# Local attention over six layers: one transfer writes each 32 tokens' values for both blocks that read them

**Profile.** One profiled execution on the slowest core, in us unless ns is written; L12 is line 12 of the kernel. 1 busy time (PEld: TensorE's weight loads), 2 busy tenths in 40 slices (PEclk: granted clock), 3 DMA queues, 4 the chain that ended last, 5 costly groups with the idle time before them and its releaser, 6 DMA issues.

```text
span 714.3 us, 18445 instructions; the slowest of 8 cores (699.1 to 714.3 us)
## 1 busy us (share of the span) xinstructions
PE 600.2 (84%) x7436; PEld 395.4 (55%) x7436; DVE 499.4 (70%) x1015; ACT 416.8 (58%) x817; POOL 331.2 (46%) x264
## 2 busy tenths in 40 slices
PE   5279798879999989965888988999898999898874
PEld 1144454535666666623566665666565666666663
DVE  5965444386774524545889887788887788899853
ACT  3322123259789922233677877677686777778740
POOL 1243211241220011055877777478578477776702
PEclk9599989999999999986999998999998999999976
DMA  8005000072211000052262163225125321211210
GB/s 266 38 2 217 1 0 1 0 203 75 60 27 35 2 1 0 1 167 54 51 198 52 51 180 86 61 58 193 43 51 171 102 61 51 50 46 47 54 47 11
DMA packets 18756, 50.23 MB, mean 70 GB/s; under 512 B 5680, under 2 KB 6704, under 8 KB 17520
## 3 DMA queue, kind: packets, MB, share of 16 engines
q1 hardware_dynamic: 17952, 34.62, 17.8%
q10 hardware_dynamic: 720, 14.44, 5.9%
HBM read 27.22 MB, written 0.20 MB: 38 GB/s over the span
## 4 chain that ended last, share of the span: by engine, by line
DVE 18%; PE 16%; SPq 10%; DMA 4%; issue 3%; ACT 3%; POOL 2%; DVEq 0%; POOLq 0%; ACTq 0%
PE banks L1738 6%; SPq L1690 5%; SPq L1692 5%; DMA lay_v_blocks<-lay_v 4%; DVE lay_qk L1940 4%; PE banks L1810 3%; DVE lay_squares L1928 3%; PE banks L1768 2%; DVE lay_qk L1924 2%; DVE lay_max L2002 2%; DVE lay_scores L2006 2%; DVE lay_qk L1934 2%; PE banks L1749 2%; PE banks L1791 1%; DVE lay_sum L2012 1%
## 5 line engine op out<-in xcount | busy, mean ns | idle before, releaser
L1738 PE MATMUL banks<-lay_weights,lay_xT 128*128 128x512 f32 x216 | 120.2, 644 | 2.1 <-ACT lay_xT L1838 2.1
L2071 POOL TENSOR_TENSOR lay_rnorm<-lay_norm,constants_sb 128x16 f32<-128x16 f32 x36 | 121.1, 3364 | 1.5
L2054 POOL TENSOR_TENSOR lay_turned<-lay_raw,lay_table 128x1024 f32<-128x1024 f32 x36 | 85.2, 2367 | 37.4 <-ACT lay_raw L1846 32.6
L100 POOL TENSOR_SCALAR norm_veps<-norm_moments 128x2 f32<-128x2 f32 x20 | 4.4, 222 | 144.2 <-DVE norm_moments L537 120.1
L1744 PE MATMUL banks<-constants_sb,lay_qk 128*128 128x128 f32 x288 | 46.9, 289 | 16.4 <-DVE lay_qk L1940 16.4
L1846 ACT ACTIVATE lay_raw<-banks 128x512 f32<-128x512 f32 x72 | 43.0, 598 | 23.2 <-PE banks L1738 19.7
L1940 DVE TENSOR_TENSOR lay_qk<-lay_qk,lay_rnorm 128x1024 f32<-128x1024 f32 x36 | 48.5, 1348 | 7.1 <-DVE lay_x_mlp L1962 3.6
L1810 PE MATMUL banks<-lay_probT,lay_v_blocks 64*64 64x32 f32 x2304 | 42.4, 224 | 12.9 <-DMA lay_v_blocks<-lay_v 11.3
L1744 PEld LDWEIGHTS banks<-constants_sb,lay_qk 128*128 128x128 f32 x288 | 35.4, 151 | 30.7 <-issue 20.6
L1810 PEld LDWEIGHTS banks<-lay_probT,lay_v_blocks 64*64 64x64 f32 x2304 | 38.9, 139 | 18.7 <-issue 11.9
L1177 DVE TENSOR_REDUCE att_max<-banks 128x1 f32<-128x384 f32 (+3 forms) x48 | 28.9, 602 | 28.8 <-PE banks L1050 27.4
(11 more groups left out here) (331 smaller groups left out, 1417.3 us busy)
## 6 DMA issues: line engine op xcount, KB each, us to landing
lay_v_blocks<-lay_v SPq DMA_DIRECT2D x276, 64.0 KB, 2.0
lay_weights<-layers ACTq DMA_DIRECT2D x5, 2820.0 KB, 11.8
weights_later_sb<-weights_later SPq DMA_DIRECT2D x1, 3787.5 KB, 13.0
lay_weights<-layers SPq DMA_DIRECT2D x1, 2820.0 KB, 13.5
weights_sb<-weights SPq DMA_DIRECT2D x1, 2636.5 KB, 14.5
att_queries<-att_rotated SPq DMA_DIRECT2D x28, 64.0 KB, 2.0
att_keys<-att_rotated SPq DMA_DIRECT2D x26, 64.0 KB, 2.0
early_sb<-early SPq DMA_DIRECT2D x1, 1592.0 KB, 18.8
```

The costliest lines, as they stand in the source:

```text
L1738: mm = e.matmul(out[:], lb.xT[:, at(n) * P:(at(n) + 1) * P], W(n, "qkv")[:, 512 * c:512 * (c + 1)], start=True, stop=True)
L2054: e.tensor_tensor(halves(lb.part[:, part_of[what]]), halves(lb.raw[:, part_of[what]])[:, :, ::-1], sin.unsqueeze(1).to_broadcast([P, H7, 2 ...
L2071: e.tensor_tensor(lb.rn[:, k, h], lb.norm2[:, k, h], half.to_broadcast([P, H7]), ALU.pow).then_inc(s[f"rnorm_ready_{what}"], 1)
```

**Old kernel.**

- time, median of 3 runs: 715.96 us (715.51 to 717.27)
- the profiled execution's own time: 716.33 us
- its span, slowest core (core 3): 714.3 us
- spans of the 8 cores: 699.1 to 714.3 us
- mean granted TensorE clock, die 0 / die 1: 0.945 / 0.950
- busy share PE / DVE / ACT / POOL, whole span: 84% / 70% / 58% / 46%
- layers stage on core 3: from about 310 us to the end

**Task.**

```python
def local_attention(q, k, v):
    b, h, n, d = q.shape
    w = WINDOW                                    # 32
    nw = n // w
    bq, bk, bv = (t.reshape(b, h, nw, w, d) for t in (q, k, v))
    def look(t):
        p = jnp.pad(t, ((0, 0), (0, 0), (1, 0), (0, 0), (0, 0)))
        return jnp.concatenate([p[:, :, :nw], p[:, :, 1:]], axis=3)
    bk2, bv2 = look(bk), look(bv)                 # 64 keys and values a block
    ...
    mask = (it < jb) | (it > jb + w) | (jb == -1)
    sim = jnp.einsum('bhwie,bhwje->bhwij', bq, bk2) * QK_SCALE
    sim = jnp.where(mask, -jnp.finfo(sim.dtype).max, sim)
    attn = jax.nn.softmax(sim, -1)
    out = jnp.einsum('bhwij,bhwje->bhwie', attn, bv2)
    return out.reshape(b, h, n, d)

for i in range(DEPTH):                            # 6
    x = attn_layer(shift_tokens(x), Wqkv[i], q_scale[i], k_scale[i], Wo[i]) + x
    x = ffn_layer(shift_tokens(x), ln_g[i], ln_b[i], W1[i], b1[i], W2[i], b2[i]) + x
```

**Change tried.** Each 32 tokens' values are written to the same partitions in their own block and in the next one, by one transfer whose source is read twice. Even blocks keep the order (before, own), odd blocks have (own, before): their score matmuls read the two halves of 32 keys in exchanged order, and the mask is exchanged with them. `lay_v_blocks` becomes one run of 12 blocks; the last has no next one. The 16, 18 or 14 transfers of a pass become 8. The wait for the pass before the previous one moves ahead of the first of them.

```diff
-        self.blocks = sbl("lay_v_blocks", [P, WT, BLOCKS7, H7 // 2, DK7])
+        self.blocks = sbl("lay_v_blocks", [P, WT * BLOCKS7, H7 // 2, DK7])
...
-    laid_by = (16, 16, 14)
...
-            count = (layer_of(n) + 1) * laid_by[at(n)]
+            count = (layer_of(n) + 1) * 2 * BLOCKS7
...
+                if n >= 2 and a < WT - 1:
+                    e.wait_ge(s["values_psum"], NU * (n - 2) + NU)
                 for r in range(2):
                     wait_read(e, ("v", r, n))
-                    v = lb.v[:, n % 2, 512 * r:512 * (r + 1)]
-                    own, before = slice(DK7 * r + WIN, DK7 * r + SPAN), slice(DK7 * r, DK7 * r + WIN)
                     for b in range(BLOCKS7):
-                        src = v[WIN * b:WIN * (b + 1)]
-                        e.dma_start(lb.blocks[own, a, b].rearrange("p h d -> p (h d)"), src).then_inc(s[f"laid{a}"], 16)
-                        if b < BLOCKS7 - 1:
-                            e.dma_start(lb.blocks[before, a, b + 1].rearrange("p h d -> p (h d)"), src).then_inc(s[f"laid{a}"], 16)
-                if a < WT - 1:
-                    if n >= 2:
-                        e.wait_ge(s["values_psum"], NU * (n - 2) + NU)
-                    for r in range(2):
-                        e.dma_start(lb.blocks[DK7 * r:DK7 * r + WIN, a + 1, 0].rearrange("p h d -> p (h d)"),
-                                    lb.v[P - WIN:, n % 2, 512 * r:512 * (r + 1)]).then_inc(s[f"laid{a}"], 16)
+                        o = DK7 * r + WIN * ((b + 1) % 2)
+                        k = BLOCKS7 * a + b
+                        readers = slice(k, min(k + 2, WT * BLOCKS7))
+                        src = lb.v[WIN * b:WIN * (b + 1), n % 2, 512 * r:512 * (r + 1)]
+                        e.dma_start(lb.blocks[o:o + WIN, readers].rearrange("p b h d -> p b (h d)"),
+                                    src.unsqueeze(1).to_broadcast([WIN, readers.stop - readers.start, 512])).then_inc(s[f"laid{a}"], 16)
...
-                            keys = at(n) * P + WIN * b
-                            mm = e.matmul(pair[WIN * b:WIN * (b + 1), odd, j * SPAN:(j + 1) * SPAN],
-                                          lb.qT[r, 4 * i + j, n % 2, WIN * b:WIN * (b + 1)], lb.kT[r, 4 * i + j, keys:keys + SPAN],
+                            keys = lb.kT[r, 4 * i + j, at(n) * P + WIN * b:at(n) * P + WIN * b + SPAN].rearrange("p (t k) -> p t k", t=2)
+                            mm = e.matmul(pair[WIN * b:WIN * (b + 1), odd, j * SPAN:(j + 1) * SPAN].rearrange("p (t k) -> p t k", t=2),
+                                          lb.qT[r, 4 * i + j, n % 2, WIN * b:WIN * (b + 1)], keys[:, ::-1] if b % 2 else keys,
                                           start=False, stop=True, skip_group_check=True)
...
-                                              lb.blocks[rows, at(n), b, block_place(h)[1]],
+                                              lb.blocks[rows, BLOCKS7 * at(n) + b, block_place(h)[1]],
...
-            e.memset(lb.blocks[:, 0, 0], 0.0).then_inc(s["first_zeroed"], 1)
+            e.memset(lb.blocks[:, 0], 0.0).then_inc(s["first_zeroed"], 1)
...
+    swapped = ((np.arange(P) // WIN % 2)[:, None] * WIN + np.arange(SPAN)[None]) % SPAN
-    addl("band_masks", np.concatenate([np.where(nothing_before, MASKED, band), band], 1))
+    addl("band_masks", np.concatenate([np.take_along_axis(m, swapped, 1) for m in (np.where(nothing_before, MASKED, band), band)], 1))
```

**Outcome.** Run time went down by 1.4%.

| | before | after |
|---|---|---|
| time, median | 716.31 us (4 runs, 715.51 to 717.27) | 705.93 us (4 runs, 703.37 to 708.01) |
| ratio | | 0.9857, 95% interval 0.9828 to 0.9886 |
| spans of the 8 cores in the profile | 699.1 to 714.3 us | 700.6 to 706.1 us |
| their mean | 706.6 us | 702.5 us |
| stage of the layers, first to last of the 18 passes, by core | 336.3 to 349.3 us, mean 342.3 | 335.3 to 336.1 us, mean 335.7 |

What follows compares the result with a forecast made beforehand. The prediction took TensorE as busiest engine, VectorE close behind, with TensorE waiting 11.3 us for SyncE's serial transfers. All waits should go, about 60%, 7 us, counting at the end: 709 us, range 702.5 to 715.

Steps and rivals of the forecast that it cites:

- The 18 transfers of a pass that are named ahead: SyncE's handing out of values in the layers' passes: 14 to 18 transfers a pass, one after the other, 0.575 us each.
- The sum: Values' transfers in a pass of 16: 16 × 0.575 + 2.0 = 11.2 us until the last has landed.
- issuing costs about the same whatever the size: SyncE's transfers: issue cost hardly hangs on bytes; the load of x took 0.416 us for 256 KB.
- the values 4.6 us earlier: Values' transfers: with eight a pass needs 8 × 0.575 + 2.0 = 6.6 us, 4.6 us less.
- all 11.3 us of TensorE's waits for these transfers go: TensorE's 9 waits for the values: longest 2.2 us, so all 11.3 us should go.
- the exchanged halves of the keys cost the matmuls nothing: Score matmuls, 2,304 of 64 columns, mean 229 ns: exchanged halves leave as many columns; the mask is exchanged beforehand.
- about 60%, 7 us, reach the end: Whole kernel: of the 11.3 us of waits about 60%, 7 us, is real gain, giving 709 us.
- the range: Whole kernel's time after the change: 702.5 to 715 us.
- not all of it reaches the end: Behind the DMA stands VectorE, nearly as full as TensorE, already waited for 9.1 us at the probabilities' transposes.
- the forecast: Whole kernel's time after the change: 709 us; faster 0.80, same 0.11, slower 0.09.
- It took every pass for alike: Values' transfers in the layers' passes: 0.575 us for each issue and 2.0 us for the last landing.

**Why the prediction was right: the late values, and what a long stall does to the clock.**

The time fell from 716.31 to 705.93 us. The cause is that SyncE issues 8 instead of 14 or 16 transfers a pass, so that the values lie ready before TensorE wants them. (The 18 transfers of a pass that are named ahead don't occur: 276 are 6 × (16 + 16 + 14). The sum used 16.) With two transfers per 32 tokens put back into the kernel after, and all else left, the slowest core of a die took 714.2 us in the mean, read in the same way as 715.4 before and 703.1 after. With the 8 transfers cut to half their bytes it stayed at 703.4. So it is the number of issues, 575 to 586 ns each, one behind the other, and neither the bytes nor the new order of the keys. With all transfers of before, but value matmuls that read a constant tile and wait for none, the mean core took 702.6 us, against 707.5 before and 701.1 after: it is the wait for them that costs.

Point by point:

- **The prediction said that issuing costs about the same whatever the size.** Right: 586 instead of 575 ns for 128 instead of 64 KB. It took 2.0 us for the landing; it is 2.4. It put the values 4.6 us earlier: 8 × 0.586 + 2.4 = 7.1 us against 11.2, so 4.1. What it took as the same everywhere, 0.575 us an issue and 2.0 us for the landing, isn't: the last point but one tells where. The Trainium skill, page "DMA: Bandwidth & Descriptors", section "Issuing engines are not separate DMA queues", calls the sequencer's time to initiate a DMA "usually small relative to the DMA itself". For one transfer the trace agrees, 0.575 against 2.0 us; for 16 in a row it doesn't, as 16 × 0.575 = 9.2 us of issuing stand before one landing of 2.0 us.
- **It said that all 11.3 us of TensorE's waits for these transfers go.** Right: the trace after has none, on any core.
- **It said that the exchanged halves of the keys cost the matmuls nothing.** Right: median 216 and mean 231 ns before and after, and with the transfers unmerged again in the new layout the kernel is as slow as before, not slower.
- **It said that of the 11.3 us about 60%, 7 us, reach the end, because VectorE stands behind.** This term was mis-sized: 10.4 us came, inside the range. It treated all stalls ahead of the first value matmuls of a pass (`V0`) alike, and no row gave it the 60%. The short ones are absorbed more fully than it said: in the 120 steady passes of the eight cores of before, the 52 with a stall of up to 1 us take 19.78 us in the mean, against 19.73 without one, which fits a pace of 19.7 us set by VectorE's work, as the kernel after keeps it too: of the chain that ended last between 400 and 600 us at least 64% runs through VectorE there. Most of the long ones cost more than their own length: the 7 passes with 1.7 to 2.0 us take 22.7 us, the 4 with more than 2 us 23.7. On core 3, the one whose rows the prediction read, the stage shrank by 13.8 us, more than the whole 11.3 us of its waits; so "not all of it reaches the end" was wrong there. That the total still came within 3.1 us of the forecast is in part luck: that core started the stage 2.3 us later in the profile of after, and core 1, which had no stall above 1.5 us before and started the stage 5.6 us later, is now the slowest.
- **What it left out is TensorE's clock.** In a stall of 2.25 us on core 3 the granted clock is still 1.00, at its end it falls to 0.50 and stays there for about 7 us (0.66 over the 10 us with the stall), and the same two projections take 2.07 instead of 1.02 us. That is the lower of the two levels, 1.2 instead of 2.4 GHz. The Trainium skill, page "TensorE: Matmul & The Clock Gate", section "What's actually happening", has these two levels and lets recent activity choose between them; the trace agrees, with 2.07 / 1.02 = 2.03. Three such passes on core 3 (24.4, 22.9 and 23.9 us) had 6.2 us of stalls and cost 71.2 − 3 × 19.7 = 12.1 us. That is most of the 13.8 us by which the stage shrank on that core (349.3 to 335.5 us). The kernel before has a comparison of its own: of two passes of core 0 with the same stall of 1.94 us, the one that went on at full clock took 21.0 us, the one at the lower level 24.0; and two passes of the same tile with stalls of 1.50 and 1.51 us took 20.4 us on core 1 and 22.2 us on core 2, where the clock fell. Above 1.3 us of stall, the 5 passes without slowed projections take 20.3 to 21.0 us, the 11 with them 22.2 to 24.6.
- **That this is the clock, and not the lateness alone, was tried.** In the kernel after, four passes had their values delayed by extra issues: the pass with 9 of them grew from 19.7 to 22.6 us, the one with 12 to 25.2. With the same delays and TensorE multiplying zeros meanwhile they were 20.8 and 22.5 us, though the values were still 0.1 to 0.2 us less late. So of the excess roughly a half to two thirds is the clock, the rest the lateness itself. (Of the other two passes, the one with 8 went from 20.8 to 20.3 us. The one with 10, which loads weights, went the other way, from 23.4 us to 26.2 to 34.8 on five of six cores: its last values took up to 12.6 us to land.) Products of zeros in every pass of the kernel before settled nothing (712.3 against 715.4 us, while the mean core rose from 707.5 to 710.7): they cost in the passes that had no stall.
- **It took every pass for alike, with 0.575 us an issue and 2.0 us to land.** The long stalls come from the passes in which that failed, and these lie beside the loads of a layer's weights (2820 KB, issued by ScalarE). Of the 11 passes of before with a stall above 1.7 us, 6 are passes in which such a load went out 2.6 to 2.9 us behind the last transfer, and that transfer took 4.4 to 4.6 us to land. In the other 5 a load had gone out 7.6 to 7.9 us ahead of the first transfer, and single issues took up to 2.0 us, so that SyncE needed 12.6 to 13.5 us from the first to the end of the last, where the median pass needs 10.2. In the kernel after such passes exist too, with up to 9.6 instead of the usual 5.1 us, but with 8 issues the values are still in time. That the load causes these delays fits the times and was not tried by itself.
- **It reasoned from one core, the slowest.** The number of long stalls differs between cores: 3 passes of 22 us and more on core 3, none on cores 1, 5 and 6. The time is the slowest core's, so it falls by more (714.3 to 706.1 us in the profiles) than the mean core (706.6 to 702.5 us; 701.1 over the four runs of after). After the change the stage takes 335.3 to 336.1 us on every core.

Open: why transfers and issues near a load take longer in one pass than in the like pass of another core; why of two equal stalls one lowers the clock and one doesn't; and whether the 16 transfers cost something apart from the wait. With their waits gone the mean core had 702.6 us, against 701.1 after.

**What to carry to other kernels.**

Where many small transfers leave one queue behind each other, what the consumer sees is their number times the issue time; one transfer that reads its source twice halves it, if the layout lets both copies lie on the same partitions. Don't take the median issue and landing for every pass: here single issues took 2.0 instead of 0.575 us beside a big load. Split TensorE's waits by length before you sum them: short ones may vanish in another engine's pace, while one after which the matmuls' durations double costs more than itself. Read such passes on all cores, since the slowest one counts.

**What the runs showed of the hardware beyond that.**

Values' transfers that meet a layer's load of 2820 KB can wait for much of it. In the kernel before the loads went out shortly before the last values landed (one of them at 420 to 424 us on cores 0, 3, 4 and 7), and the landings that TensorE waited for on these cores took at most 4.58 us; in the kernel after single ones take up to 6.3 us, and nobody waits. In the kernel after with one loading pass delayed by 10 extra issues, and products of zeros ahead of its `V0`, the last transfer went out 0.02 us ahead of the load on one core: it landed after 10.28 us, TensorE stood still for 8.57 us behind its products, and the pass took 31.6 us; on four of the five other cores read the same pass took 26.2 to 34.8 us, on one 21.2.
